# Squares summed by ScalarE, kept pairs at every eighth place, and a moved copy of x

## The diff under test

The squares of the second image's projection are summed by ScalarE in place of VectorE's batch statistics; the sum of the projection itself comes from a sum over the normalized tokens, taken by VectorE's multiplication and multiplied with the weights once at the end. The convolution's input is read from a second input, each block of x rolled by one row and column, so the row kept in front and the copied column go, and the padding is one column a row. The kept pairs stand at places 4, 12, 20, ... of the 64.

```diff
-PADW = W + 2
+ROWP = W + 1
+XHW = ROWS * ROWP + 2
+SPREAD = PAIRS // OWN_PAIRS
+OWN_AT = 4
...
+def is_own(pair):
+    return 0 <= pair < PAIRS and pair % SPREAD == OWN_AT
+def owns_before(pair):
+    return len(range(OWN_AT, max(pair, 0), SPREAD))
+def images_of(pair):
+    if is_own(pair):
+        return 0, 2 * owns_before(pair)
+    other = pair - owns_before(pair)
+    return 1 + other // OWN_PAIRS, 2 * (other % OWN_PAIRS)
...
-        self.own = self.pair < OWN_PAIRS
+        self.own = is_own(self.pair)
...
+        def padded(t, a):
+            return xhl[:, t.n % XHSLOTS, a, 0:ROWS * ROWP].rearrange("p (r w) -> p r w", w=ROWP)[:, :, 1:ROWP]
...
-                                 pair_tokens(p)[i, 0:HALF, first * TN:last * TN]).then_inc(s_low[k][p % PLSLOTS], 16)
+                                 pair_tokens(rb, p)[i, 0:HALF, first * TN:last * TN]).then_inc(s_low[k][p % PLSLOTS], 16)
...
-                t = Step(j, LAG_WRAP)
-                if t.live:
-                    act.wait_ge(s_xl, t.n + 1)
-                    v = xhl[:, t.n % XHSLOTS]
-                    act.copy(v[:, :, :, 1:2], v[:, :, :, PADW - 1:PADW]).then_inc(s_wrap, 1)
                 t = Step(j, LAG_SQ1)
                 if t.live:
...
                     act.wait_ge(s_xn, t.n + 1)
                     at_least(act, s_conv, t.n - XHSLOTS + 1)
-                    act.copy(xhl[:, t.n % XHSLOTS, 0, :, 2:PADW], normed(t)).then_inc(s_xh, 1)
+                    act.copy(padded(t, 0), normed(t)).then_inc(s_xh, 1)
...
-                t = Step(j, LAG_SUMS)
-                if t.live and t.g == TPI - 1:
-                    act.wait_ge(s_fold, t.n + 1)
-                    low = folded[:, t.pair % PLSLOTS]
-                    act.copy(low[:, 0:1, :], low[:, H:H + 1, :]).then_inc(s_wrapped_row, 1)
...
+                t = Step(j, LAG_STATS)
+                if t.live:
+                    turn, k = t.n // (AGG * TPI), t.n % (AGG * TPI)
+                    if k == 0:
+                        at_least(act, s_turn, turn - 1)
+                    act.wait_ge(s_z, 2 * (t.n + 1))
+                    ins = act.activation(zbank[1][:, 0:TN], zbank[1][:, 0:TN], ACT.Square,
+                                         accum_out=zpart[:, turn % 2, 1, k:k + 1])
+                    ins.then_inc(s_zsq, 1)
...
             def normalize(t):
                 dve.wait_ge(s_rb, t.n + 1)
-                dve.wait_ge(s_fold, (t.pair + 1) * TPI)
-                dve.wait_ge(s_wrapped_row, t.pair + 1)
-                dve.tensor_tensor(normed(t), folded[:, t.pair % PLSLOTS, ROWS * t.g:ROWS * (t.g + 1), :],
-                                  normed(t), ALU.mult).then_inc(s_xn, 1)
+                dve.wait_ge(s_fold, t.n + 1)
+                dve.tensor_tensor(rbank[:, 0:TN], folded[:, t.pair % PLSLOTS, TN * t.g:TN * (t.g + 1)],
+                                  rbank[:, 0:TN], ALU.mult).then_inc(s_xn, 1)
             def low_part(t):
                 dve.wait_ge(s_xh, t.n + 1)
-                dve.tensor_tensor(xhl[:, t.n % XHSLOTS, 1, :, 2:PADW], normed(t),
-                                  xhl[:, t.n % XHSLOTS, 0, :, 2:PADW], ALU.subtract).then_inc(s_xl, 1)
+                dve.tensor_tensor(padded(t, 1), normed(t), padded(t, 0), ALU.subtract).then_inc(s_xl, 1)
...
-                dve.tensor_tensor(v, v, ubank[:, :, 0:TN], ALU.mult).then_inc(s_u, 1)
+                ins = dve.scalar_tensor_tensor(v, v, 1.0, ubank[:, :, 0:TN], ALU.mult, ALU.mult,
+                                               accum_out=zpart[:, turn % 2, 0, at:at + 1])
+                ins.then_inc(s_u, 1)
...
             def batch_stats(t):
                 at = t.n % (AGG * TPI)
                 if at == 0:
                     at_least(dve, s_agg, t.n // (AGG * TPI))
-                for i in range(2):
-                    dve.wait_ge(s_z, 2 * t.n + i + 1)
-                    dve.bn_stats(zstat[:, 2 * at + i, :], zbank[i][:, 0:TN]).then_inc(s_bn, 1)
-            def join_stats(t):
+                dve.wait_ge(s_z, 2 * t.n + 1)
+                dve.bn_stats(zstat[:, at, :], zbank[0][:, 0:TN]).then_inc(s_bn, 1)
+            def join_first(t):
                 if t.n % (AGG * TPI) == AGG * TPI - 1:
                     turn = t.n // (AGG * TPI)
-                    dve.wait_ge(s_bn, 2 * t.n + 2)
-                    dve.bn_aggr(zturn[:, turn, 1:3], zstat[:, :, :].rearrange("p n k -> p (n k)")).then_inc(s_agg, 1)
+                    dve.wait_ge(s_bn, t.n + 1)
+                    dve.bn_aggr(zfirst[:, turn, :], zstat[:, :, :].rearrange("p n k -> p (n k)")).then_inc(s_agg, 1)
+            def join_sums(turn):
+                dve.wait_ge(s_zsq, (turn + 1) * AGG * TPI)
+                dve.wait_ge(s_u, (turn + 1) * AGG * TPI)
+                dve.tensor_reduce(zturn[:, :, turn:turn + 1], zpart[:, turn % 2], mybir.AxisListType.X, ALU.add).then_inc(s_turn, 1)
...
+                    if tz.n % (AGG * TPI) == 1 and tz.n > 1:
+                        join_sums(tz.n // (AGG * TPI) - 1)
...
+            join_sums(TURNS - 1)
             dve.wait_ge(s_agg, TURNS)
-            step(dve.bn_aggr(zmv[:, :], zturn[:, :, :].rearrange("p n k -> p (n k)")))
-            step(dve.tensor_scalar(v(0), zmv[:, 1:2], EPS_BN, None, ALU.add))
+            dve.wait_ge(s_turn, TURNS)
+            squared = zstat[:, 0:6, :].rearrange("p n k -> p (n k)")[:, 0:TURNS]
+            step(dve.tensor_reduce(zsum[:, :], zturn[:, :, :], mybir.AxisListType.X, ALU.add))
+            step(dve.tensor_scalar(zsum[:, :], zsum[:, :], 1.0 / (B * TOK), None, ALU.mult))
+            dve.sem_inc(s_bnok, 1)
+            step(dve.tensor_tensor(squared, zfirst[:, :, 0], zfirst[:, :, 0], ALU.mult))
+            step(dve.tensor_tensor(squared, squared, zfirst[:, :, 1], ALU.add))
+            step(dve.tensor_reduce(v(8), squared, mybir.AxisListType.X, ALU.add))
+            step(dve.tensor_scalar(v(8), v(8), 0.5 / TURNS, zsum[:, 1:2], ALU.mult, ALU.add))
+            dve.wait_ge(s_zmean, 1)
+            step(dve.tensor_copy(zmv[:, 0:1], banks[5][:, 0:1]))
+            step(dve.tensor_tensor(zmv[:, 1:2], zmv[:, 0:1], zmv[:, 0:1], ALU.mult))
+            step(dve.tensor_tensor(zmv[:, 1:2], v(8), zmv[:, 1:2], ALU.subtract))
+            step(dve.tensor_scalar(v(0), zmv[:, 1:2], 0.0, EPS_BN, ALU.max, ALU.add))
...
-                rows = rstd[(t.pair + 1) % 2]
-                pe.matmul(rbank[:, 0:W], pick_pair[:, (t.g - 1) % TPI, :], rows[:, TN - W:TN], start=True, stop=True)
-                pe.matmul(rbank[:, W:TN], pick_pair[:, t.g, :], rows[:, 0:TN - W], start=True, stop=True).then_inc(s_rb, 1)
+                pe.matmul(rbank[:, 0:TN], pick_pair[:, t.g, :], rstd[(t.pair + 1) % 2][:, :],
+                          start=True, stop=True).then_inc(s_rb, 1)
...
-                    width = W - 1 if tap == 2 else W
                     half = slice(HALF * i, HALF * (i + 1))
-                    dst = cbank[:, i, 0:TN].rearrange("p (r w) -> p r w", w=W)[:, :, 0:width]
-                    return pe.matmul(dst, w[half, tap, :], xhl[half, t.n % XHSLOTS, a, :, tap:tap + width], start=first, stop=last)
-                pe.wait_ge(s_wrap, t.n + 1)
+                    rows = xhl[half, t.n % XHSLOTS, a, tap:tap + ROWS * ROWP].rearrange("p (r w) -> p r w", w=ROWP)[:, :, 0:W]
+                    return pe.matmul(cbank[:, i, 0:TN], w[half, tap, :], rows, start=first, stop=last)
+                pe.wait_ge(s_xl, t.n + 1)
...
-                at_least(pe, s_bn, 2 * (t.n - 1) + i + 1)
+                at_least(pe, s_zsq if i else s_bn, t.n)
...
+            pe.matmul(banks[5][:, 0:1], wc_t[:, :], zsum[:, 0:1], start=True, stop=True).then_inc(s_zmean, 1)
...
+    rolled = [np.ascontiguousarray(np.roll(b, (1, 1), (2, 3))) for b in blocks]
```

More of the change, by code:

```diff
@@ L42 @@
 LAG_NORM = 13
-LAG_WRAP = 14
 LAG_CONV = 14
@@ L105, in pairs_loaded, with roots_stored @@
     return len(range(pair % slots, pair + 1, slots)) - len(range(pair % slots, PIECED, slots))
+def is_own(pair):
[7 more added lines that the diff above has]
+    return 1 + other // OWN_PAIRS, 2 * (other % OWN_PAIRS)
+def roots_stored(kept, pairs):
+    return 32 * len([p for p in range(min(pairs, PAIRS)) if is_own(p) and (p + 3) % 2 == kept])
 class Step:
@@ L122, in norm_round, with metaformer_layer @@
     return (n if 0 < n <= ROUNDS else None), at
-def metaformer_layer(nc, xb, conv_w, ffn_w, ffn_v, gamma, beta, out):
+def metaformer_layer(nc, xb, rb, conv_w, ffn_w, ffn_v, gamma, beta, out):
     x1_dram = nc.dram_tensor("x1_dram", (OWN, C, TOK), F32).ap()
@@ L132, in metaformer_layer, with pair_tokens @@
     out_tok = out.rearrange("b c h w -> c b (h w)")
-    def pair_tokens(pair):
-        first = 2 * (pair % OWN_PAIRS)
-        return xb[pair // OWN_PAIRS][first:first + 2].rearrange("b c h w -> b c (h w)")
+    def pair_tokens(blocks, pair):
+        core, first = images_of(pair)
+        return blocks[core][first:first + 2].rearrange("b c h w -> b c (h w)")
     with ExitStack() as ctx:
@@ L166, in metaformer_layer @@
```

(74 more changed lines are left out.)

30 lines of the change are left out of this document (15 added, 15 removed).

## The computation

```python
x = x + conv(layernorm_over_channels(x), conv_W)
    # conv: the two channel halves are summed, a band of 3 groups and 3 taps along the
    # row of 56 (zero padded); input and output are rolled by 1 (columns, rows)
t = x as tokens (b, 3136, 128)
z = layernorm(t) @ ffn_W.T
z = (z - mean(z)) * rsqrt(var(z) + 1e-5) * gamma + beta   # over all 128*3136 tokens
y[t] = sigmoid(z[t] + y[t-1] @ ffn_V.T)                   # along the 3136 tokens
out = t + y
```

## Baseline

| | |
|---|---|
| time, median of 3 runs | 2632.01 us (2630.47 to 2633.37) |
| profiled execution: its time, span of the slowest core | 2630.67 us, 2628.8 us |
| spans of the 8 cores | 2623.9 to 2628.8 us |
| PE, PEld busy | 2447.6 us (93%), 1027.9 us (39%) |
| DVE busy | 2363.7 us (90%) |
| POOL busy | 2132.1 us (81%) |
| ACT busy | 1926.6 us (73%) |
| DMA queue 1 | 495.31 MB, 72.4% of 16 engines' span |

### Its profile

The page is one execution under the profiler, slowest core; times in us unless marked ns, Lnnn a source line. Parts: engine busy times, 40 slices in busy tenths (PEclk is TensorE's granted clock), DMA queues, the critical chain, the costliest instruction groups (busy, mean ns, idle before and its releaser), DMA issues. The chain is left out here.

```text
span 2628.8 us, 50563 instructions; the slowest of 8 cores (2623.9 to 2628.8 us)
## 1 busy us (share of the span) xinstructions
PE 2447.6 (93%) x18284; PEld 1027.9 (39%) x18284; DVE 2363.7 (90%) x3494; ACT 1926.6 (73%) x3416; POOL 2132.1 (81%) x1217
## 2 busy tenths in 40 slices
PE   4899989999999999999999999999999999799996
PEld 1333333333333333333333333333333333276664
DVE  4688889999999999999999999999999999889995
ACT  3666667777777777777777777777777776477774
POOL 5677879999999999999999999999999996644444
PEclk8999999999999999999999999999999999999998
DMA  8989898777777777777778878777777772445522
GB/s 203 267 232 248 225 250 198 188 191 193 192 191 191 193 191 191 191 190 190 188 193 197 197 197 196 194 194 191 187 190 191 192 187 91 161 134 197 197 99 99
DMA packets 82094, 498.62 MB, mean 190 GB/s; under 512 B 9848, under 2 KB 18092, under 8 KB 67756
## 3 DMA queue, kind: packets, MB, share of 16 engines
q1 hardware_dynamic: 81844, 495.31, 72.4%
HBM read 437.27 MB, written 51.69 MB: 186 GB/s over the span
## 5 line engine op out<-in xcount | busy, mean ns | idle before, releaser
L355 POOL TENSOR_TENSOR arena<-arena 128x896 f32<-128x896 f32 x440 | 920.2, 2091 | 254.5 <-ACT arena L612 254.1
L537 POOL TENSOR_TENSOR arena<-arena 128x896 f16<-128x896 f32 x448 | 857.6, 1915 | 28.0 <-ACT arena L630 23.1
L952 PE MATMUL banks<-arena,cw_all 64*128 64x448 f16 x7056 | 745.8, 353 | 40.7 <-DVE arena L771 34.9
L589 ACT ACTIVATE arena<-arena 128x896 f32<-128x896 f32 x448 | 426.0, 951 | 410.0 <-DVE arena L771 410.0
L771 DVE TENSOR_TENSOR arena<-arena,banks 128x896 f32<-128x896 f32 x448 | 480.9, 1074 | 60.1 <-PE banks L952 43.7
L967 PE MATMUL banks<-arena,wc_h 128*128 128x448 f16 x1792 | 487.4, 354 | 35.7 <-POOL arena L537 31.6
L788 DVE BATCH_NORM_STATS2 arena<-banks 128x6 f32<-128x448 f32 x896 | 516.2, 617 | 3.8 <-PE banks L967 3.7
L952 PEld LDWEIGHTS banks<-arena,cw_all 64*128 64x128 f16 x7056 | 320.8, 94 | 446.1 <-issue 143.8
L779 DVE TENSOR_TENSOR arena<-arena,banks 128x896 f32<-128x896 f32 x448 | 483.5, 1079 | 2.6 <-PE banks L939 0.5
L984 PE MATMUL banks<-arena,sel_pair 128*32 128x448 f32 x896 | 429.7, 562 | 35.2 <-DVE arena L355 17.9
L612 ACT ACTIVATE arena<-arena 128x896 f32<-128x896 f32 x448 | 425.3, 950 | 32.8 <-DMA arena<-x 24.8
(11 more groups left out here) (129 smaller groups left out, 2789.5 us busy)
## 6 DMA issues: line engine op xcount, KB each, us to landing
arena<-x SPq DMA_DIRECT2D x64, 1792.0 KB, 10.9
arena<-x SPq DMA_DIRECT2D x124, 784.0 KB, 18.9
arena<-x SPq DMA_DIRECT2D x64, 1344.0 KB, 15.6
arena<-x SPq DMA_DIRECT2D x132, 448.0 KB, 12.9
arena<-x SPq DMA_DIRECT2D x124, 336.0 KB, 16.0
x_dram<-arena SPq DMA_DIRECT2D x8, 3136.0 KB, 22.3
arena<-x_dram SPq DMA_DIRECT2D x4, 6272.0 KB, 22.8
out_x<-arena SPq DMA_DIRECT2D x4, 6272.0 KB, 20.1
```

The costliest lines, as they stand in the source:

```text
L355: eng.tensor_tensor(low, low, two_steps(k + TN, up_at(t)), ALU.add).then_inc(s_fold, 1)
L537: pool.tensor_tensor(ul[:, t.n % 3], xs[:, t.pair % XSLOTS, :, TN * t.g:TN * (t.g + 1)], uh[:, t.n % 3], ALU.subtract).then_inc(s_ul, 1)
L589: act.activation(x1sq[:, t.n % 2], xs[:, t.pair % XSLOTS, :, TN * t.g:TN * (t.g + 1)], ACT.Square).then_inc(s_sq1, 1)
L952: return pe.matmul(dst, w[half, tap, :], xhl[half, t.n % XHSLOTS, a, :, tap:tap + width], start=first, stop=last)
```

## On the chip

Run time stayed within half a per cent, up by 0.4%.

| | before | after |
|---|---|---|
| time, median of 15 runs | 2632.01 us | 2639.77 us |
| ratio | | 1.004, 95% interval 1.0023 to 1.0057 |
| profiled execution, span of the slowest core | 2628.8 us | 2636.2 us |

The kernel became slower by 0.4%, where 4% less was forecast.

A forecast was written before the change was run, and what follows sets the result against it. Pass A was taken as bound by TensorE, with VectorE no longer holding it and GpSimd at times: 2632 - 86 (steps) - 28 (kept pairs) + 3 (end of statistics) = 2521 us. Predicted: 2524 us, range 2496 to 2580 us.

The forecast's parts named there:

- the length of a step once VectorE is relieved: Pass A's steps: 4.59 us each with GpSimd still holding at times, 0.22 x 392 = 86 us less.
- TensorE's own floor: TensorE's convolution of one step to the next in pass A, nothing holding it: from 4.53 to about 4.49 us.
- the end of the statistics: Where the statistics are finished: one product and several tiny steps in a row added, about 3 us more.
- The strongest counter-case of the prediction: Pass A: all wait for ScalarE if its square costs 0.9 us; 4.9 us a step, near 2660 us; slower: chance 0.05.

## Afterwards

### Why the prediction was wrong

The forecast was 2524 us, and the kernel took 2640. Main cause, shown: in a plain pair (one that is not kept) GpSimd, and not VectorE, stands between TensorE and its own rate. Six of a pair's seven spans from join to join are full of GpSimd's work: six joins, six low parts and three parts of the root in 27.5 us before the change and 27.8 after, with only 0.6 and 0.9 us of waits in them. In the seventh, where the root of a pair is made, it idles 2.04 us for a chain that leads from its own join over VectorE's clamp of the variances and sum of x1 and over ScalarE's squares to its next join. That span takes 6.13 us in both kernels. (A join adds the two channel halves of a new step; a low part is what a float16 copy leaves of the tokens after the second normalization; the root is the reciprocal standard deviation; the clamp keeps the variances under it from going below zero; the hand-over is the place where a pair's sums go to the root.) Taking half of GpSimd's low part away cut 73 us; leaving out ScalarE's new square altogether cut 20 us; freeing the clamp from its wait for GpSimd cut about 29 us.

The step that failed is the length of a step once VectorE is relieved: 4.59 us were forecast, 32.1 us a pair, and a plain pair took 33.95 us, 4.85 us a step, against 33.65 before; over 56 plain pairs these 1.8 us are 102 of the 119 us between the forecast's sum of 2521 us and the result. Two things were wrong in it: GpSimd was counted with its busy time and without its waits (item 3), and VectorE's freed time was counted as gained (item 1). By edits of one thing each, the clamp's wait is worth 0.45 us of a plain pair, ScalarE's square 0.40 and half of GpSimd's low part 1.17; no run joins them.

1. Forecast: with one of two statistics less, VectorE falls to 4.0 us a step and no longer holds TensorE. The busy time fell as said (188 us in all). But TensorE's convolution still waits 0.55 us for VectorE's sum of x1 at each hand-over (0.46 or 0.67 us before, by turns), since the freed 0.62 us lay just ahead of the clamp. The clamp, a float32 instruction with one input tile, from SBUF to SBUF, takes 0.43 us where no instruction of GpSimd is in its way; started in the middle of GpSimd's instruction it ends only 0.25 us behind that one's end, and takes 1.12 us after the change in place of 0.49 or 0.72. In the form with a summed output it takes 0.65 us beside GpSimd, a plain pair falls from 33.95 to 33.50 us and the kernel goes from 2638 to about 2609 us; the same edit in the kernel before leaves plain pairs as they were and wins only in the kept ones. A freed interval was counted as time without asking what the next instruction would then wait for.

   The Trainium skill, SBUF — State Buffer, "Who interferes with whom", says that a `tensor_scalar` in a two-port mode and a GpSimd instruction take one shared pair of ports as a whole, and that the later one waits for the full length of the earlier; the form that also writes its accumulator does not take the pair. The trace agrees on both: an end 0.25 us behind GpSimd's end, and 0.65 us for the other form. That the clamp runs in such a mode is inferred from this; no row names the mode.

2. Forecast: TensorE's own floor falls from 4.53 to 4.49 us a step. It stayed at 4.54. The product that was dropped had 56 columns, and its 0.04 us went to the one that grew from 392 to 448: from the first product of the first root's spread to the first of the second root's it is 0.21 us before and 0.20 after. The convolution with full rows takes 1.84 in place of 1.83 us.

3. Forecast: GpSimd, with 30.8 us of work in a pair of 31.4 us, holds only at times, which makes 4.59 us a step. Its busy time was right, its waits were left out of the sum. 30.8 us of work and 2.6 us of waits for ScalarE's squares at the hand-over (0.60 ahead of the span's first join, 2.04 ahead of its next) are nearly all of the 33.65 us of a pair before the change; these waits stood in the trace before (31.8 us in 400 us) and were taken for slack. With half of the low part left out, a plain pair takes 32.78 us.

4. Forecast: ScalarE rises to 4.2 us a step, harmless unless the square costs 0.9 us. Its cost was right (0.53 us and 0.18 for the sum). It cost time by where it stands: ahead of the root's first part on GpSimd it makes GpSimd wait 0.36 us a pair, and moved behind the root, TensorE waits 1.14 us a pair for its bank. Leaving it out brings a plain pair from 33.95 to 33.55 us. This is why plain pairs became longer by 0.30 us and not only stayed as they were.

5. Forecast: kept pairs, which took 5.71 us a step because their stores crowd the DMA, take 5.2 when spread out, 28 us less. The 5.71 us was an average over two things. Before, a kept pair is mostly steps of 5.27 us, which is TensorE with its two further sums, and two steps of 7.94 and 6.89 us around the hand-over; after, it is six steps of 5.28 us and one of 8.57 us. The sums alone are 5.28 - 4.54 = 0.74 us a step (0.6 was the estimate), and the DMA share of 0.93 in that stretch did not set these steps, which take the same at 0.83 after. So there was little to win by spreading: a kept pair among plain ones costs 6.1 us over a plain one, one in a row cost 6.5, a gain of 3 us for eight. (With both statistics back on VectorE it costs 8.7, and that kernel took 2635.4 us.) What the change did win is in the filling at the start: the first two intervals of seven steps fell from 63.4 to 52.7 us, 11 us, of which the next two gave back 4. Which part of the change did that was not tried. At the kept hand-over VectorE is held twice in a row, by the join and by the low part (the timeline of after, VectorE and GpSimd):

```profile
222.90 2.09 POOL L389 TENSOR_TENSOR arena<-arena 128x896 f32<-128x896 f32 x1 [3.50 <-ACT arena L641]
...
224.23 1.23 DVE L782 TENSOR_TENSOR arena<-arena 32x448 f32<-32x448 f32 x1
...
224.94 2.26 POOL L572 TENSOR_TENSOR arena<-arena 128x896 f16<-128x896 f32 x1
...
225.50 1.96 DVE L784 TENSOR_SCALAR arena<-arena,epsc 64x448 f32<-64x448 f32 x1
...
227.38 1.07 DVE L803 TENSOR_TENSOR arena<-arena,banks 128x896 f32<-128x896 f32 x1
```

   The Trainium skill, SBUF — State Buffer, "Who interferes with whom", has a VectorE instruction with two inputs in SBUF contend with a GpSimd instruction that reads SBUF. The trace agrees: the subtraction of two SBUF tiles (L782, 32x448) takes 1.23 us and ends 0.47 us behind the join, while an addition of the same shape with one input in PSUM (L778) takes 0.61 us beside a running GpSimd.

6. Forecast: the end of the statistics becomes 3 us longer. It did not: 377.8 us from the last sum of x1 to the end before, 377.5 after.

The account against the kernel before: 63 intervals of 0.30 us are +19 us, the filling -11 and +4, the kept pairs -3; the sum, +9, is near the +7.7 us between the last sums of x1. The strongest counter-case of the prediction (everybody waits for ScalarE, 2660 us) did not come: in this order ScalarE's new work was a wait of 0.36 us a pair, 0.05 us a step.

Open: why the filling became shorter was not tried; its first four intervals take 124.5 us here and 124.1 to 128.8 us in the five variants of the changed kernel.

### What to carry to other kernels

Before counting an interval freed on one engine, take the step of the pipeline where a chain crosses the engines, and follow it from one start of the busiest engine to its next: only what is on that chain counts, and an instruction that lasts until GpSimd's running one ends (the clamp here) ends no earlier when the work ahead of it shrinks. It can also end later: with more work ahead of it, started 2.01 and not 1.99 us behind the join, the clamp lasted through GpSimd's next instruction as well, 2.19 us in place of 0.43. The waits of an engine that has little other slack belong in its sum (30.8 us of work were 33.65 us a pair). An average over a stage (5.71 us a step) should be split into its steps before a cause is put to it. Work that is moved to a less busy engine is to be placed by its order in that engine's queue: it has a reader that waits for it and a successor that it delays.

### What the runs showed of the hardware

- A float32 `tensor_scalar` of 64x448, SBUF to SBUF: 0.43 us where it starts 0.35 us ahead of GpSimd's instruction or 0.10 to 0.15 us before one's end, 0.65 to 0.67 us in the form with a summed output wherever it falls, and up to 2.19 us beside GpSimd, shown in the profile as busy time of VectorE and not as a wait. It ends 0.24 to 0.25 us behind the end of the GpSimd instruction that holds it.
- The hold has a second side: in both kernels GpSimd's low part takes 2.03 to 2.06 us where it starts during the clamp, and 1.87 to 1.94 us otherwise; in the kept pairs, beside the subtraction of two SBUF tiles, 2.26 us.
- ScalarE's sum output costs a read of 0.18 us behind the instruction, VectorE's 0.08 us.
- Rows of odd length cost the convolution nothing that shows: 18 products of 448 columns, read from rows of 57 float16 values, take 1.84 us; before, from rows of 58 and with 440 columns in a third of the products, 1.83 us.
